# Weighted rows of two deformable blocks as four K=32 matmuls in column groups

**Profiler page.** How to read it: one execution, slowest core, us unless ns; L and a number is a source line. 1 busy time by engine, 2 the same in 40 slices (tenths; PEclk the granted TensorE clock), 3 DMA queues, 4 the chain that set the end, 5 groups by cost and what they waited for, 6 DMA issues and landing times.

```text
span 513.1 us, 11688 instructions
## 1 busy us (share of the span) xinstructions
PE 467.1 (91%) x3441; PEld 408.8 (80%) x3441; DVE 433.9 (85%) x719; ACT 411.2 (80%) x549; POOL 278.0 (54%) x191
## 2 busy tenths in 40 slices
PE   1897899999999999999999898999995599999994
PEld 0694799999999999999997346999991236899993
DVE  4898579988988998989897874898999887589897
ACT  5486899999999999999999797877765188787771
POOL 6244566666666566665667200588880000278884
PEclk9899899999999999999999999999997889999998
DMA  5500000000000000000000000000000000000001
GB/s 141 122 6 1 1 2 2 0 0 0 0 0 0 0 0 0 0 0 0 0 0 0 0 1 0 2 0 0 0 1 1 0 2 1 1 0 0 1 0 42
DMA packets 3504, 4.17 MB, mean 8 GB/s; under 512 B 1769, under 2 KB 2732, under 8 KB 3482
## 3 DMA queue, kind: packets, MB, share of 16 engines
q1 hardware_dynamic: 2956, 3.41, 2.5%
q10 hardware_dynamic: 528, 0.52, 0.3%
HBM read 2.36 MB, written 0.52 MB: 6 GB/s over the span
## 4 chain that ended last, share of the span: by engine, by line
PE 78%; DVE 11%; ACT 5%; issue 4%; POOL 1%; DMA 1%; DVEq 0%; ACTq 0%; POOLq 0%
PE PB L1233 30%; PE PB L1347 24%; PE PB L1217 6%; PE PB L1329 4%; PE PB L1248 4%; PE PB L1240 3%; DVE XR L773 3%; PE PB L1313 2%; PE PB L1173 2%; PE PB L1412 1%; PE PB L1184 1%; ACT HAT L671 1%; DVE BST L750 1%; DVE HAT L906 1%; DMA X<-in_x 1%
## 5 line engine op out<-in xcount | busy, mean ns | idle before, releaser
L1233 PE MATMUL PB<-ARENA,HAT 128*128 x1152 | 181.5, 300 | 0.3 <-issue 0.3
L1233 PEld LDWEIGHTS PB<-ARENA,HAT 128*128 128x128 f32 x1152 | 161.4, 190 | 3.1 <-issue 0.9
L826 DVE TENSOR_TENSOR PROD<-PB,ROWH 128x480 f32<-128x480 f32 x192 | 117.9, 653 | 22.6 <-PE PB L1233 19.5
L1347 PEld LDWEIGHTS PB<-ARENA,HAT 128*128 128x128 f32 x1152 | 128.8, 192 | 3.3 <-issue 3.3
L1347 PE MATMUL PB<-ARENA,HAT 128*128 x1152 | 129.1, 275 | 2.4 <-ACT ARENA L678 2.4
L671 ACT ACTIVATE HAT<-ROWH,PCONST 32x1152 f32<-32x1152 f32 x72 | 90.2, 1253 | 11.0 <-PE PB L1347 10.1
L524 ACT ACTIVATE HAT<-PB 128x512 f32<-128x512 f32 x153 | 85.5, 597 | 12.0 <-PE PB L1217 11.4
L400 POOL TENSOR_TENSOR PROD<-PROD 128x720 f32<-128x720 f32 x32 | 53.8, 1681 | 59.4 <-DVE PROD L826 59.4
L532 ACT ACTIVATE HAT<-HAT,PCONST 128x1024 f32<-128x1024 f32 x66 | 82.9, 1256 | 0.5
L838 DVE TENSOR_REDUCE VAL<-PROD 128x144 f32<-128x1440 f32 x64 | 78.8, 1273 | 4.8 <-DVE PROD L826 1.5
L1217 PE MATMUL PB<-ARENA,SELB 110*128 (+1 forms) x306 | 59.0, 274 | 3.7 <-ACT HAT L524 2.7
(11 more groups left out here) (156 smaller groups left out, 616.6 us busy)
## 6 DMA issues: line engine op xcount, KB each, us to landing
X<-in_x SPq DMA_DIRECT2D x1, 512.0 KB, 3.9
ARENA<-PROD SPq DMA_DIRECT2D x4, 128.0 KB, 2.8
out<-RES SPq DMA_DIRECT2D x1, 512.0 KB, 2.6
ROWD<-in_selb SPq DMA_DIRECT2D x1, 495.0 KB
TOGEN<-in_togen SPq DMA_DIRECT2D x1, 288.0 KB
WR<-in_wr SPq DMA_DIRECT2D x2, 144.0 KB, 2.4
ARENA<-RES ACTq DMA_DIRECT2D x2, 128.0 KB, 3.1
ARENA<-RES SPq DMA_DIRECT2D x2, 128.0 KB, 3.6
```

What stands on the lines that cost most here:

```text
L826: ins = nc.vector.tensor_tensor(prod.rearrange("p (m r w) -> p m r w", m=nb, w=w), z.rearrange("p (m r w) -> p m r w", m=nb, w=w), rowh.un ...
L1233: ins = nc.tensor.matmul(o, lhs, rhs, start=True, stop=True)
L1347: ins = nc.tensor.matmul(Z_BANK[j * 2 + k][:, (t - a) * R_COLS:(t - a + 1) * R_COLS].rearrange("p (y o) -> p y o", y=R_WIN), HATR[:, parit ...
```

**Old kernel.**

| | us |
|---|---|
| median of 3 runs | 515.04 |
| lowest, highest | 513.7, 515.16 |
| the profiled execution: time | 514.86 |
| the profiled execution: span | 513.1 |
| TensorE matmul busy | 467.1 (91%) |
| VectorE busy | 433.9 (85%) |
| ScalarE busy | 411.2 (80%) |
| GpSimd busy | 278.0 (54%) |
| weighted rows, TensorE busy (128 records, both blocks) | 33.8 |

**Task.**

```python
# B, C, H, W = 4, 32, 32, 32; K = 3; 9 taps
def deform(x, offsets, mask, w, b):            # blocks 2 and 4
    # dy, dx (and the mask of block 2) are 3x3 convolutions of x
    y  = dy + row + ky                         # per tap and output pixel
    xs = dx + col + kx
    samp = bilinear(x, y, xs)                  # zero outside the map
    return einsum('bckhw,ock->bohw', samp * mask, w) + b   # block 4: no mask, no b
...
x = x + L0(gn(x))    # block 1: grouped deformable conv, offsets from a 1x1 conv
x = x + L1(gn(x))    # block 2: modulated deformable 3x3 conv
x = x + L2(gn(x))    # block 3: plain 3x3 conv behind a tile mask
x = x + L3(gn(x))    # block 4: deformable 3x3 conv
```

**Change tried.** The block diagonal XNB, its clearing and its four copies go. A weighted row becomes four matmuls, one for each batch: 32 rows of the unshifted copy in XR as 32x32 weights, written to 32 partitions of the bank. Rows 0 to 3 run between the two halves of the convolution, in the place of two warming matmuls; the rows go round six banks instead of four, the two new ones being those of the convolution, so rows 4 and 5 wait until the offsets have been read out of them. VectorE takes rows 10 and 14 over from ScalarE, and the copies move within both programs. The diff, without names of semaphores and constants:

```diff
-DVE_ROWS = [y for y in range(H) if y % 4 == 0 or (y % 4 == 2 and y < 8)]
+DVE_ROWS = [y for y in range(H) if y % 4 == 0 or (y % 4 == 2 and y < 16)]
...
-        XNB = RELMSK[:, 0:H * P].rearrange("p (y m) -> p y m", y=H)
...
+        ROW_BANK = Z_BANK + D_BANK
...
-            nc.gpsimd.memset(XNB, 0.0).then_inc(xnb_zero, 1)
...
# ScalarE
                     act.wait_ge(s["fc_mm"], y + 1)
                     nc.scalar.copy(FC[:, R_PAD + y, :, :].rearrange("p t o -> p (t o)"),
-                                   Z_BANK[y % 4][:, 0:R_TERMS]).then_inc(s["fc_act"], 1)
+                                   ROW_BANK[y % 6][:, 0:R_TERMS]).then_inc(s["fc_act"], 1)
...
                 offsets(0)
-                act.wait_ge(xnb_zero, 1)
-                act.wait_ge(copy_act, 2 * n)
-                for b in range(XNB_ACT):
-                    part = slice(b * C, (b + 1) * C)
-                    nc.scalar.copy(XNB[part, :, b * W:(b + 1) * W],
-                                   XR[C:2 * C, b, 1:H + 1, :]).then_inc(s["xnb_ready"], 1)
+                weighted_row(1)
+                weighted_row(3)
                 offsets(1)
...
-                weighted_row(1)
                 block(0, 0)
-                weighted_row(3)
-                block(0, 1)
                 weighted_row(5)
                 weighted_row(7)
+                block(0, 1)
+                weighted_row(9)
+                weighted_row(11)
                 block(0, 2)
-                weighted_row(9)
-                weighted_row(10)
-                weighted_row(11)
+                weighted_row(13)
+                weighted_row(15)
                 block(0, 3).then_inc(s["hat_done"], 1)
                 if modulated:
...
-                for y in ACT_ROWS[7:]:
+                for y in ACT_ROWS[8:]:
                     weighted_row(y)
# VectorE
-                dve.wait_ge(xnb_zero, 1)
-                dve.wait_ge(copy_act, 2 * n)
-                for b in range(XNB_ACT, B):
-                    part = slice(b * C, (b + 1) * C)
-                    nc.vector.tensor_copy(XNB[part, :, b * W:(b + 1) * W],
-                                          XR[C:2 * C, b, 1:H + 1, :]).then_inc(s["xnb_ready"], 1)
+                weighted_rows(0, 4)
                 turn(0)
...
-                weighted_rows(0, 2)
                 turn(1)
                 dve.wait_ge(s["pos_ready"], 1)

                 nc.vector.tensor_reduce(RMAX[:, 0:1], RELR, AX.XY, ALU.max)
-                weighted_rows(2, 4)
+                weighted_rows(4, 6)
                 link(nc.vector.tensor_reduce(RMAX[:, 1:2], RELR, AX.XY, ALU.min))
                 reach_beyond(s, R_LO, R_HI)
-                weighted_rows(4, 8)
+                weighted_rows(6, 10)
                 reach_flag(s)
-                weighted_rows(8, 16)
+                weighted_rows(10, 16)
                 reach_everywhere(s)
# TensorE
-            def conv(n, done):
+            def conv(n, done, between=None):
...
                     if j == 1:
-                        keep_warm(2, T_BANK)
+                        if between:
+                            between()
+                        else:
+                            keep_warm(2, T_BANK)
...
                     for y in range(first, end):
-                        if y >= 4:
-
-                            if y - 4 in DVE_ROWS:
-                                pe.wait_ge(s["fc_dve"], DVE_ROWS.index(y - 4) + 1)
+                        if y in (4, 5):
+                            pe.wait_ge(s["ox_ready"], y - 3)
+                        elif y >= 6:
+                            if y - 6 in DVE_ROWS:
+                                pe.wait_ge(s["fc_dve"], DVE_ROWS.index(y - 6) + 1)
                             else:
-                                pe.wait_ge(s["fc_act"], ACT_ROWS.index(y - 4) + 1)
-                        nc.tensor.matmul(Z_BANK[y % 4][:, 0:R_TERMS], XNB[:, y, :], weights[:, :],
-                                         start=True, stop=True).then_inc(s["fc_mm"], 1)
-
-                conv(convw, s["ox_mm"])
-                pe.wait_ge(s["xnb_ready"], B)
-                weighted_rows(0, 8)
+                                pe.wait_ge(s["fc_act"], ACT_ROWS.index(y - 6) + 1)
+                        for b in range(B):
+                            ins = nc.tensor.matmul(ROW_BANK[y % 6][b * W:(b + 1) * W, 0:R_TERMS], XR[C:2 * C, b, y + 1, :],
+                                                   weights[C:2 * C, :], start=True, stop=True)
+                        ins.then_inc(s["fc_mm"], 1)
+
+                conv(convw, s["ox_mm"], lambda: weighted_rows(0, 4))
+                weighted_rows(4, 8)
                 flag(s)
```

More of the change, by code:

```diff
@@ L40 @@
 KC = K * C
-XNB_ACT = 3
 VC = HALVES * TAPS * 16
@@ L257, in build @@
                   "half_sum", "val_ready", "t_ready", "vt_done", "w_ready", "y_done", "y_zero", "res_mm", "x_done", "x_added")
-        names_r = ("xnb_ready", "fc_mm", "fc_act", "fc_dve", "ox_mm", "ox_ready", "pos_first", "pos_ready", "msk_ready",
+        names_r = ("fc_mm", "fc_act", "fc_dve", "ox_mm", "ox_ready", "pos_first", "pos_ready", "msk_ready",
                    "far_ready", "far_t", "flag_ready", "flag_b", "px_ready", "px_turned",
@@ L265, in build @@
         S1, S3 = ({n: sem(f"{layer}_{n}") for n in names_r} for layer in ("l1", "l3"))
-        xnb_zero, fc_zero, hat_zero = sem("xnb_zero"), sem("fc_zero"), sem("hat_zero")
+        fc_zero, hat_zero = sem("fc_zero"), sem("hat_zero")
+        ROW_BANK = Z_BANK + D_BANK
         XT_BANK = [PB[n] for n in (0, 1, 6, 7)]
@@ L971, in weighted_rows @@
                         nc.vector.tensor_copy(FC[:, R_PAD + y, :, :].rearrange("p t o -> p (t o)"),
-                                              Z_BANK[y % 4][:, 0:R_TERMS]).then_inc(s["fc_dve"], 1)
+                                              ROW_BANK[y % 6][:, 0:R_TERMS]).then_inc(s["fc_dve"], 1)
                 def turn(fill):
```

**Outcome.** The kernel now needs 5.5% more time.

| | before | after |
|---|---|---|
| median, us | 514.57 (4 runs) | 542.68 (4 runs, 541.81 to 544.17) |
| ratio, 95% interval | | 1.055, 1.0533 to 1.0568 |
| the profiled execution: time, span, us | 514.86, 513.1 | 541.81, 539.9 |
| mean granted TensorE clock of the span | 0.977 | 0.92 |
| weighted rows, TensorE busy, us | 33.8 | 55.9 |

The kernel became 28.1 us slower. The chain of waits of the changed kernel in block 4 (start us, us, engine, line, records), which answers to the earlier trace rows: L1177 and L1181 serve the flag, L1321 makes the weighted rows.

The account below looks back on a forecast made before the run. TensorE was taken to set the row stage's end in blocks 2 and 4, rows 8 to 31 waiting behind VectorE's flag. 515.0 - 0.2 (block 4) - 0.6 (block 2) = 514.2 us, between 511.5 and 518.5.

Parts of the forecast that it names:

- I take the row to stay at 0.50 us: Weighted rows on TensorE: four 32-column matmuls overlap as in the conv, so a row still takes 0.50 us.
- The rival that was named: 48 rows behind the flags: sixteen short weight loads and matmuls need 0.60 us, 4.8 us more, 519.0 us; slower had 0.27.
- The two gains: Block 4's flag no longer queuing behind rows 6 and 7, 0.2 us; block 2's bank wait covered by six banks, 0.6 us.
- 0.2 us were counted: Block 4: gains only where the flag no longer queues behind rows 6 and 7, about 0.2 us.
- 0.6 us were counted: Block 2: six banks cover TensorE's 0.88 us wait for ScalarE; with later sigmoid and row 26's wait, 0.6 us gained.
- 1.6 foreseen: Block 2: ScalarE copies rows 13 and 15 first, so sigmoid, VectorE's row hats and row 20 come about 1.6 us later.
- the removal of the diagonal store: Four copies on ScalarE and VectorE go; the chain of waits does not hold them.

**Why the prediction was wrong.**

The prediction was 514.2 us, between 511.5 and 518.5; measured were 542.68.

- The main cause: weighted rows as four matmuls over 32 array rows do not keep TensorE's clock. It is granted at 0.50 instead of 1.00 for the 24 rows behind each flag, a row takes 0.98 instead of 0.50 us, and the sampling loops begin at the low clock, which makes them 5.1 us longer. With these two sizes the forecast's own sum comes out: 514.2 us, 48 rows at 0.48 us more (23.0 us) and 5.1 us give 542.3. Four runs show the cause. With only the row's form changed in the kernel before, the time was 542.9 us, in a single run. With 96 array rows in place of 32 in the changed kernel, at the same count of instructions, it was 518.1. With three warming matmuls added where TensorE stands idle ahead of the flag, the kernel with 32 array rows took 537.7 us and that with 96 took 514.1: 23.6 us for the array rows alone.
- The step that failed is "I take the row to stay at 0.50 us". It was drawn from the conv, whose four column groups overlap, and the overlap does hold: 32 records of 0.40 us in 2.14 us for rows 0 to 3. The Trainium skill, "TensorEngine Tiling (Array Packing)", Key Properties, says that different tiles can run weight loads and matmuls in parallel; the trace agrees with this number. What the step left out is the clock. The conv reads 96 array rows and is over in 2.8 us, so it could show nothing of the clock under a long series of matmuls over 32.
- The busy share did not warn. TensorE was busy 16.0 of 17.2 us in the stretch of rows 16 to 31, at a clock of 0.50. The Trainium skill, "TensorE: Matmul & The Clock Gate", Part 1, explains the clock by how busy TensorE has been, with the throttle as the default that activity releases. By that rule, as an estimate, 24 us of rows with almost no gap would have released it, and a row would have taken 0.52 us, as rows 0 to 3 did; the trace of this kernel differs. What did win the clock back in these runs were matmuls over 128 array rows and rows over 96.
- A cost of another kind that the prediction did not have: with rows 0 to 7 done early, TensorE idles 2.7 us ahead of the flag in block 2 and 3.0 us in block 4, and the clock falls in or just after this stretch even with 96 array rows. Filling it took the time from 518.1 to 514.1 us, so with 96 array rows this costs 4.0 us. It is no separate share of the 28.1 us: in the kernel before with only the row's form changed, TensorE was idle for at most 0.7 us between the conv and the flag, and the loss was as large. The kernel before idled 0.87 us there and kept 1.00.
- The rival that was named, a row of 0.60 us because sixteen short instructions do not fit, had the right term and the wrong reason: at full clock they fit (0.50 us), and the excess was 0.48 us a row, not 0.10. Its price, 519.0 us, lay above the stated range already.
- The two gains can be judged only with the clock held, with rows over 96 array rows and the idle stretch filled. That kernel was level with before, at 514.1 us and 0.9997 of its time (0.9987 to 1.0006), so the 0.8 us that were counted did not show. In block 4, where 0.2 us were counted, the stage from the conv to the loop took 19.15 us against 19.17: the flag did not come earlier, since VectorE's own work ahead of it ended 5.4 us after the conv, against 5.0. In block 2, where 0.6 us were counted, the stage took 19.9 us against 20.3. The sigmoid came 1.7 us later behind the conv (1.6 foreseen), and row 26 did wait for row 20's bank, 0.61 us, as foreseen.
- The prediction gave the removal of the diagonal store no gain of its own, as its four copies stand on engines that the chain of waits does not hold. That agrees with the kernel just named, which is without the store and level with before; no run takes the store away alone.

What stays open: the runs change the array rows of the stationary and of the streamed operand together, so they do not say which of the two counts, nor whether it is the number of rows or where they lie in the array; and the number of rows between 32 and 96 that is enough was not tried.

**What to carry to other kernels.**

Before replacing a full matmul by packed small ones, ask what the granted clock will do: here a change with equal streaming time halved the clock for 24 rows and for the first 4.7 and 5.6 us of the loops behind them. Read the clock by stretch, not by the span's mean (0.92 here). A test with a zero-padded contraction separates the array rows in use from the count of instructions and columns, and here it cost no streaming time (0.50 us a row at full clock). Moving work forward from a wait also opens an idle stretch, which cost the clock here even with 96 array rows (4.0 us).

**What the runs showed of the hardware.**

Matmuls over 32 array rows, in four column groups, did not hold the clock at 1.00: it fell among them with TensorE busy 3.00 of 3.00 us in one kernel and 2.40 of 2.40 us in another. Nor did they win it back in 24 us, with TensorE busy 7.5 of 7.5 and 16.0 of 17.2 us. Matmuls of the same count and columns over 96 array rows won it back 3.4 us after the fall in block 2 and 6.8 us after it in block 4, and kept it. For that, streamed weights that are zero in 64 of the 96 rows sufficed, with stationary data that is not zero. Three 128x128 matmuls of 512 columns won it back as well. Idle stretches of 2.7 and 3.0 us ahead of rows over 96 array rows went with a fall to 0.50.
